# The attention edge stage on turns of four slots, with an adding gather for the target rows

## What was changed

`attention_edges` is rewritten on the scheme of `edge_layer`: turns of four slots, one semaphore for each event (`past` waits for the event of a slot), pay rows and gathered rows in four buffers, all scratch in two. The source rows are gathered into `feat`; the target rows are then gathered onto the same bytes with `compute_op=ALU.add`, once the slot's source rows have landed. The tables keep 160 columns instead of 224 (the two repeated components are gone, with the VectorE copies that made them). VectorE forms all products of vector and y1 in one operation (`outer`, 1152 elements a partition) and takes dot and cross product from its parts. ScalarE scales by y0, and takes the copies out of PSUM. The path s*y1 of the first product goes through TensorE before y1 is applied: `m1` has 352 columns in place of 480 and three transposes a group in place of four. TensorE runs the first product of slot j and the second of slot j-1 as one row of eight units, with the radial product of slot j+2 ahead of the last. SyncE stores the results, which ScalarE did.

The core of the diff; the old body of `attention_edges` stands above, and lines that only name tiles and semaphores are left out:

```diff
-WRAP = CS + 5 * CV
...
-def outer_steps(dve, st, out, xs, xv, y, y0, w, tmp, cross, fresh, scaled=None):
...
-    tab_w = WRAP if layer == 1 else D
+    tab_w = D
...
-            def wrap(g):
...
-                    dve.tensor_copy(out[n][:, tiles, D:], out[n][:, tiles, CS:CS + 2 * CV]).then_inc(cells, 1)
...
+def attention_edges(nc, d, s, wt):
...
+        pay = [sb(f"pay{b}", [P, G, WD]) for b in range(4)]
+        feat = [sb(f"feat{b}", [P, G, D]) for b in range(4)]
+        scaled = two("scaled", [P, G, D])
+        m1, m2 = two("m1", [P, G, 352]), two("m2", [P, G, 480])
+        pairs1, pairs2 = two("pairs1", [P, G, 3, 96]), two("pairs2", [P, G, 3, 96])
+        PRODUCT, GATE, LOGIT, M2 = 11, 3, 4, 7
...
         @block.gpsimd
         def _(pool):
+            def source(j):
+                past(pool, product_steps, j - 4, PRODUCT)
+                loaded(pool, j)
+                for g in range(G):
+                    pool.indirect_dma_start(out=feat[j.mod(4)][:, g, :], out_offset=None, in_=d.table2s,
+                                            in_offset=bass.IndirectOffsetOnAxis(
+                                                ap=pay[j.mod(4)][:, g, 1:2].bitcast(I32), axis=0)
+                                            ).then_inc(source_in[j.mod(4)], 16)
+            def target(j):
+                pool.wait_ge(source_in[j.mod(4)], Turn(j.n // 4 * 4, j.r).times(4 * G, 16 * G))
+                for g in range(G):
+                    pool.indirect_dma_start(out=feat[j.mod(4)][:, g, :], out_offset=None, in_=d.table2d,
+                                            in_offset=bass.IndirectOffsetOnAxis(
+                                                ap=pay[j.mod(4)][:, g, 30:31].bitcast(I32), axis=0),
+                                            bounds_check=NPAD - 1, oob_is_err=True, compute_op=ALU.add
+                                            ).then_inc(target_in[j.mod(4)], 16)
+            def step(j):
+                if (j + 1).real():
+                    source(j + 1)
+                if j.real():
+                    target(j)
+            turns(pool, step, 1, 0)
         @block.scalar
...
+            def copy_m(j, g):
+                past(act, m_turned, j - 1, G, g + 1)
+                act.activation(m_t[g % 2][0:96, 0:P], m_ps[g % 2][0:96, 0:P], ACT.Copy).then_inc(m_copied, 1)
+                act.activation(m_t[g % 2][:, P:3 * P], m_ps[g % 2][:, P:3 * P], ACT.Copy).then_inc(m_copied, 1)
...
+            def take(j):
+                b = j.mod(2)
+                past(act, mixed, j)
+                act.activation(vec_a[b][:, :, :], a_ps, ACT.Copy).then_inc(taken, 1)
+                yield
+                act.activation(lin[b][:, :, :], mix_ps[:, :, 0:CS], ACT.Copy).then_inc(taken, 1)
+                yield
+                act.activation(sig[b][:, :, :], mix_ps[:, :, CS:CS + 96], ACT.Sigmoid).then_inc(taken, 1)
+                yield
+                past(act, m2_turned, j - 2, G)
+                past(act, taken, j, 3)
                 for g in range(G):
+                    act.activation(m2[b][:, g, 0:CS], sig[b][:, g, 0:CS], ACT.Copy, scale=y0_of(j, g)
+                                   ).then_inc(gate_scaled, 1)
+            def scale_vectors(j, chunks):
+                b = j.mod(2)
+                past(act, gate_steps, j, GATE)
+                for g in chunks:
+                    to = m2[b][:, g, 96:].rearrange("p (i c) -> p i c", i=3)[:, :, CS:CS + CV]
+                    act.activation(to, vv[b][:, g, :, :], ACT.Copy, scale=y0_of(j, g)).then_inc(vec_scaled, 1)
...
+            def scale_feat(j, chunks):
+                b = j.mod(2)
+                fetched(act, j)
+                past(act, product_steps, j - 2, PRODUCT)
+                for g in chunks:
+                    act.activation(scaled[b][:, g, :], feat[j.mod(4)][:, g, :], ACT.Copy, scale=y0_of(j, g)
+                                   ).then_inc(scaled_made, 1)
+            def step(j):
+                if (j + 2).real():
+                    copy_attr(j + 2)
+                for g in range(G):
+                    if j.real():
+                        copy_m(j, g)
+                    if (j - 1).real() and g < 2:
+                        scale_vectors(j - 1, (2 * g, 2 * g + 1))
+                if (j + 2).real():
+                    scale_feat(j + 2, (0, 1))
+                parts = take(j) if j.real() else iter(())
+                for g in range(G):
+                    if (j - 1).real():
+                        copy_m2(j - 1, g)
+                    next(parts, None)
+                    if (j + 2).real() and g < 2:
+                        scale_feat(j + 2, (2 + g,))
+                if (j - 1).real():
+                    copy_value(j - 1)
+            turns(act, step, 2, 1)
         @block.tensor
...
+            def radial(j):
+                past(pe, at_copied, j)
+                past(pe, product_steps, j - 1, PRODUCT)
                 for g in range(G):
                     mm = pe.matmul(w_ps[:, g, 0:224], at_in[:, :], wt["rbf"][:, 224 * g:224 * (g + 1)], start=True,
                                    stop=True, skip_group_check=True)
+                mm.then_inc(w_made, 1)
...
+            def mix_first(j, g):
+                mt = m_t[g % 2]
+                if g == 0:
+                    past(pe, gate_steps, j - 1, GATE)
+                    past(pe, value_made, j - 2, 2)
+                past(pe, m_copied, j - 1, 2 * G, 2 * g + 2)
+                pe.matmul(mix_ps[:, g, 0:D], mt[0:96, 0:P], wt["first_s"], start=True, stop=True, skip_group_check=True)
+                pe.matmul(a_ps[:, g, :], mt[0:64, P:2 * P], wt["first_v"][0:64, :], start=True, stop=True,
+                          skip_group_check=True)
+                pe.matmul(mix_ps[:, g, D:D + CV], mt[64:128, P:2 * P], wt["first_v"][64:128, :], start=True, stop=True,
+                          skip_group_check=True)
+                mm = pe.matmul(mix_ps[:, g, D + CV:D + 3 * CV], mt[:, 2 * P:3 * P], wt["first_bx"], start=True, stop=True,
+                               skip_group_check=True)
+                if g == G - 1:
+                    mm.then_inc(mixed, 1)
...
+            def step(j):
+                if (j + 2).real():
+                    turn(j + 2)
+                units = [(turn_first, mix_first, j, g) for g in range(G) if j.real()]
+                units += [(turn_second, mix_second, j - 1, g) for g in range(G) if (j - 1).real()]
+                for n, (turned_by, mixed_by, i, g) in enumerate(units):
+                    turned_by(i, g)
+                    if n > 0:
+                        before = units[n - 1]
+                        before[1](before[2], before[3])
+                if (j + 2).real():
+                    radial(j + 2)
+                if units:
+                    last = units[-1]
+                    last[1](last[2], last[3])
+            turns(pe, step, 2, 1)
         @block.vector
+            def outer(st, pairs, v, j):
+                return st.did(dve.tensor_tensor(pairs, spread(v, 2, 3), spread(y_of(j), 3, 96), ALU.mult))
+            def of_pair(pairs, b, a):
+                return pairs[:, :, b, CV * a:CV * (a + 1)]
+            def product(j):
+                b = j.mod(2)
+                st = Steps(dve, product_steps)
+                st.base = j.times(PRODUCT)
+                past(dve, m_turned, j - 2, G)
+                loaded(dve, j)
+                fetched(dve, j)
+                pairs, xs, sc, m = pairs1[b][:, :, :, :], feat[j.mod(4)][:, :, 0:CS], scaled[b], m1[b]
+                bx = m[:, :, 160:].rearrange("p g (i c) -> p g i c", i=3)
+                w = w_ps
+                at1 = outer(st, pairs, feat[j.mod(4)][:, :, CS:], j)
+                past(dve, w_made, j)
+                st.did(dve.tensor_tensor(m[:, :, 96:160], w[:, :, CS:2 * CS], xs, ALU.mult))
+                st.wait(at1)
+                at2 = st.did(dve.tensor_tensor(sum2[b][:, :, :], of_pair(pairs, 0, 0), of_pair(pairs, 1, 1), ALU.add))
+                for i in range(3):
+                    a, c = (i + 1) % 3, (i + 2) % 3
+                    at3 = st.did(dve.tensor_tensor(crossed[b][:, :, i, :], of_pair(pairs, c, a), of_pair(pairs, a, c),
+                                                   ALU.subtract))
+                st.wait(at2)
+                at4 = st.did(dve.tensor_tensor(dot[b][:, :, :], sum2[b][:, :, :], of_pair(pairs, 2, 2), ALU.add))
+                past(dve, scaled_made, j, G)
+                st.did(dve.tensor_tensor(m[:, :, 0:CS], w[:, :, 0:CS], sc[:, :, 0:CS], ALU.mult))
+                st.did(dve.tensor_tensor(bx[:, :, :, 0:CV], spread(w[:, :, 128:160], 2, 3),
+                                         sc[:, :, CS:].rearrange("p g (i c) -> p g i c", i=3), ALU.mult))
+                st.wait(at4)
+                st.did(dve.tensor_tensor(bx[:, :, :, CV:2 * CV], spread(w[:, :, 192:224], 2, 3), crossed[b][:, :, :, :],
+                                         ALU.mult))
```

(182 more changed lines are left out.)

215 lines of the change are left out of this document (35 added, 180 removed).

## What the kernel has to compute

```python
# per edge e with nodes src, dst; s: 64 scalars, v: 32 vectors of 3; y0, y1 from edge_attr_4
s = (xn_s @ Ws_src)[src] + (xn_s @ Ws_dst)[dst]
v = (xn_v @ Wv_src)[src] + (xn_v @ Wv_dst)[dst]
w = rbf @ W_rbf                                  # 224 weights of the edge, in five parts
ts, tv = _cg_tp(s, v, y0, y1, *parts(w))         # y0*s, v.y1 | s*y1, v*y0, v x y1
logit = sum(alpha_dot * leaky_relu(ts @ W_alpha))        # 4 heads
val_s, val_v = ts @ Ws_val, tv @ Wv_val
gate = sigmoid(val_s @ Wg)
val_s, val_v = sigmoid(val_s), gate * val_v
ts2, tv2 = _cg_tp(val_s, val_v, y0, y1, w2)
value = heads(ts2 @ Ws_vlin, tv2 @ Wv_vlin)
# then a softmax of logit over the edges of each dst, and the sum of value by it
...
```

## The kernel as it stood

| what | value |
|---|---|
| time, median of 2 runs | 6687.41 us (6669.1 to 6705.72) |
| the profiled execution's own time | 6685.52 us |
| its span | 6683.7 us |
| its mean granted TensorE clock | 0.91 |
| busy: PE, PEld | 5262.3 us (79%), 3981.1 us (60%) |
| busy: DVE, ACT, POOL | 5127.3 us (77%), 2438.6 us (36%), 3693.2 us (55%) |
| software DMA queue (gathers and scatters) | 283.14 MB, 20.6% of 16 engines |

### One profiled run, no edit

The page is one execution under the profiler, slowest core; times in us unless marked ns, Lnnn a source line. Parts: engine busy times, 40 slices in busy tenths (PEclk is TensorE's granted clock), DMA queues, the critical chain, the costliest instruction groups (busy, mean ns, idle before and its releaser), DMA issues. The chain is left out here.

```text
span 6683.7 us, 115797 instructions
## 1 busy us (share of the span) xinstructions
PE 5262.3 (79%) x27971; PEld 3981.1 (60%) x27971; DVE 5127.3 (77%) x16105; ACT 2438.6 (36%) x7499; POOL 3693.2 (55%) x3603
## 2 busy tenths in 40 slices
PE   2767676649999788886888888888888846688886
PEld 2544444435555655555788887888788845555555
DVE  5866666628888399985888888888888867679996
ACT  0111111128998433333333333333333322233332
POOL 0277777756776277771544444454454413257773
PEclk9999999999999799997888888888888866689998
DMA  4133333325556244452332333332232434434444
GB/s 190 45 98 92 92 96 89 97 71 130 132 132 128 67 111 112 111 105 75 83 78 76 76 78 79 75 78 77 78 79 75 69 85 118 108 89 112 113 112 82
DMA packets 542761, 633.98 MB, mean 95 GB/s; under 512 B 248790, under 2 KB 422646, under 8 KB 540390
## 3 DMA queue, kind: packets, MB, share of 16 engines
q0 software_dynamic: 160448, 283.14, 20.6%
q1 hardware_dynamic: 345382, 306.79, 15.4%
q10 hardware_dynamic: 36864, 43.27, 1.9%
HBM read 441.83 MB, written 199.61 MB: 96 GB/s over the span
## 5 line engine op out<-in xcount | busy, mean ns | idle before, releaser
L702 POOL DMA_INDIRECT l_nodes<-table,l_pay x1536 | 1523.0, 992 | 746.7 <-issue 405.0
L790 PE MATMUL pair<-l_msg,l_hot 128*128 128x384 f32 (+1 forms) x3072 | 1213.1, 540 | 180.4 <-DVE l_msg L860 154.2
L726 ACT ACTIVATE l_scaled<-l_nodes,l_pay 128x160 f32<-128x160 f32 x2560 | 858.1, 415 | 901.9 <-DMA l_nodes<-table,l_pay 680.8
L1392 POOL DMA_INDIRECT att_there<-table2s,att_pay x512 | 532.8, 1041 | 1034.4 <-DVE att_m L576 787.6
L790 PEld LDWEIGHTS pair<-l_msg,l_hot 128*128 128x128 f32 x3072 | 580.0, 199 | 615.1 <-issue 431.5
L443 PE MATMUL pair<-now,place_hot_t 26*128 26x128 f32 x1664 | 658.2, 497 | 0.0
L1410 ACT ACTIVATE att_m_t<-pair 96x128 f32<-96x128 f32 x1024 | 279.2, 273 | 954.1 <-PE pair L1486 954.1
L1392 POOL DMA_INDIRECT att_here<-table2d,att_pay x512 | 539.9, 1054 | 156.0 <-issue 156.0
L524 POOL DMA_INDIRECT sorted_s<-place_pay,sorted_row x416 | 413.6, 994 | 310.5 <-issue 310.5
L1486 PE MATMUL pair<-ident,att_m 128*128 128x128 f32 x3072 | 555.1, 298 | 0.0
L423 ACT ACTIVATE now<-pair 26x128 f32<-26x128 f32 x832 | 222.2, 267 | 889.9 <-PE pair L441 888.6
(11 more groups left out here) (340 smaller groups left out, 11454.3 us busy)
## 6 DMA issues: line engine op xcount, KB each, us to landing
krow<-keyrow SPq DMA_DIRECT2D x104, 512.0 KB, 5.3
agg<-l_acc SPq DMA_DIRECT2D x256, 192.0 KB
value<-att_value ACTq DMA_DIRECT2D x128, 320.0 KB
sum_value<-value SPq DMA_DIRECT2D x128, 320.0 KB
agg<-l_acc SPq DMA_DIRECT2D x128, 240.0 KB
l_nodes<-table,l_pay POOLq DMA_INDIRECT x1536
sorted_s<-fill SPq DMA_DIRECT2D x8, 2208.0 KB
l_pay<-sorted_s SPq DMA_DIRECT2D x128, 138.0 KB
```

The costliest lines, as they stand in the source:

```text
L702: pool.indirect_dma_start(out=nodes[b][:, g, :], out_offset=None, in_=table, in_offset=bass.IndirectOffsetOnAxis(ap=pay[b][:, g, 1:2].bitc ...
L726: act.activation(scaled[j.mod(2)][:, g, i, :], nodes[b][:, g, :], ACT.Copy, scale=y).then_inc(scaled_made, 1)
L790: mm = pe.matmul(sum_ps[j.mod(2)], hot[j.mod(2)][:, g, :], msg[j.mod(2)][:, g, :], start=(g == 0), stop=(g == G - 1))
L1392: pool.indirect_dma_start(out=rows[:, g, :], out_offset=None, in_=table, in_offset=bass.IndirectOffsetOnAxis(ap=pay[b][:, g, at:at + 1].bi ...
```

## Timing with the edit

Run time went up by 31.7%.

The changed kernel takes 8809.02 us (median of 2 runs, 8805.3 to 8812.75) against 6687.41 us: 1.3173 times as long, 95% interval 1.3111 to 1.3236. The profiled execution has a span of 8803.4 us.

A forecast was written before the change was run, and what follows sets the result against it. TensorE was to bound the attention edge stage at about 13.0 us a slot instead of 16.98; over 128 slots 509 us go, shorter table rows and a longer pipeline start offsetting each other: 6180 us, range 6040 to 6380.

The forecast's parts named there:

- VectorE's work: Attention edge stage: the shorter list of VectorE operations takes 11.9 us a slot, overlapped some 10.6, where 14.4 was busy before.
- ScalarE's work: Attention edge stage: ScalarE, at 6.5 us a slot, takes on twelve small scalings, an estimated 3.3 us, and some copies.
- GpSimd's eight gathers: Attention edge stage: GpSimd still issues eight gathers a slot, each 1.05 us and 0.3 us of issue: 10.8 us.
- The rest hidden by buffers four deep: Attention edge stage: TensorE bounds at about 13.0 us a slot, and buffers four deep hide the rest.
- TensorE at 12.9 us a slot: Attention edge stage: from 14.7 us, four transposes fewer save 0.4 and half the radial product's 2.8 us saves 1.4.
- The way to the other side: Attention edge gathers: adding ones holding GpSimd or DMA over twice as long make 18.5 us a slot, near 6880 us; slower 0.08.

## Review

### Why the prediction failed

The prediction was 6180 us and a faster kernel; it took 8809.02 us. Two of its steps failed: the overlap between the engines, which is the main cause, and TensorE's term. Step by step:

**VectorE's work: right.** Forecast were 10.6 us a slot after 14.4. The slot has 25 VectorE instructions; with the cycle cut by GpSimd's order, 215 of them were busy 85.55 us, 9.9 us a slot, and the outer product of 1152 elements took 1.35 us, as estimated from smaller ones. (The listed operations add up to 11.7 us and not to the 11.9 that was carried on; nothing hangs on it.)

**ScalarE's work: about right.** 6.5 us and 3.3 us of scalings were forecast, and some copies; the slot has 34 ScalarE instructions, and with the cycle cut by GpSimd's order 281 of them in 81.74 us make 9.9 us.

**GpSimd's eight gathers: too low, but not the cause.** Forecast were 10.8 us a slot. An adding gather holds GpSimd for 1.56 us and a plain one 0.97, with 0.3 us of issue: 12.5 us.

**"The rest hidden by buffers four deep": the step that failed, and the main cause of the slowdown.** The prediction counted buffers and each engine's work, and not the order in which the programs use them. GpSimd queues the adding gathers of slot j+2 behind the source gathers of j+3; those need the edge row of j+3, whose buffer is held until the last scaling of slot j-1; and ScalarE waits for the rows of j+2 ahead of the gates of j, on which the next such scaling depends. Four buffers ahead come down to a chain that has to go round once for every slot: 33.62 us a slot in place of 16.98. Cut at either of two links it lets go. With only the two gathers' order swapped the kernel took 7539.4 us; with only a second copy of the edge rows, and so an earlier release and load of the first, 7523.0 us, about 1286 us of the 2122 lost. Both keep every adding gather and the low clock (0.51 and 0.52).

Why the target rows could fall behind at all: an adding gather must wait until the source rows lie in the buffer, so the program puts another slot's gathers in between. The Trainium skill (DMA: Bandwidth & Descriptors, Rules for kernel authors) says of an accumulating DMA that it reads its destination and writes it later with nothing holding the bytes in between, and tells to wait for the earlier DMA's semaphore; the kernel does so, and no run here shows what happens without the wait.

**TensorE at 12.9 us a slot: the second step that failed.** The radial product was to take 1.4 us, half of its time before, once it stood between other matmuls, and all else to keep its time. It takes 3.3 us a slot. With the cycle cut, TensorE is busy 189.54 of 200 us and needs 22.5 us a slot, since its granted clock there is 0.52, the lower level (1.2 GHz) nearly all the time. In the kernel before it was 0.53 over the radial product and 1.00 over the 13 us behind it. Doing the radial product twice, with the edge rows released early, brought the clock to 0.80 and the kernel from 7523.0 to 6872.5 us, although TensorE had more to do. So some 860 us of the loss, what is left above 6661.5 us with the cycle cut, go with the low clock, and 650 of them came back. The Trainium skill (TensorE: Matmul & The Clock Gate, Part 1) has "the default state is throttled, and activity releases the throttle"; the doubled product agrees (0.52 to 0.80), while the engine that was 95% busy without it stayed at 0.52. Why the narrow matmuls keep a high clock in one kernel and not in the other is left open; the pairs of matmuls of 64 rows are ruled out (made 128 rows high, 7557.1 us at 0.51).

At the full clock the amount of work was forecast about right. Where the doubled product kept the clock at 1.00, three slots took 15.37 us each and TensorE was busy 39.81 of 44.00 us, 13.9 us a slot; without the second product, half of 3.27 us, that is an estimated 12.3. With all 128 slots at 15.37 us in place of 23.71 the kernel would take near 6460 us, less than before the change: an estimate, and no run kept the clock up through the stage.

The low clock does not account for the first part. With the cycle left in, the doubled radial product raised the clock from 0.50 to 0.65 and the kernel took 8894.4 us; as that product lies in the cycle itself, this alone does not settle it. But of the 34.0 us of one turn 16.9 pass with the load, the gathers and their landing, which hold no work of TensorE. Even if a full clock halved all the rest, an estimated 25 us a slot would remain, 8 above the old period.

**The way to the other side had the right sign and the wrong mechanism.** It put the danger in adding gathers of over twice the time. They hold GpSimd 1.5 to 1.6 times as long as a plain one, and made plain, with the order and all waits as they are, the kernel still took 8397.9 us: the adding is worth 3.1 us a slot of the 16.6 lost.

### What to carry to other kernels

Before the work of the engines is summed, follow one buffer from its release to its next release, through the program order of each engine as well as its waits, and count how many slots the ring spans; its length over that number is a floor for the period, whatever the busy shares say. A gather that has to wait for another one's data gets a place in the queue, and that place can tie it to a later slot. And a term of TensorE taken from a trace holds at the clock of that trace: a new order of the same matmuls can have another.

### What the runs showed of the hardware

- An indirect DMA that adds 128 rows of 160 floats onto SBUF held GpSimd for 1555 ns (median of 512), the same gather without the add for 1016 ns. From issue to landing it took 3.4 us against 2.6 (medians).
- Some adding gathers took longer: with the order swapped, minimum, median and maximum were 1539, 1578 and 3237 ns, and VectorE worked beside the long ones (2.67 us from 4503.90, 3.23 us from 4506.87). In the changed kernel as it is, where VectorE stood idle beside them in the part read (3300 to 5400 us), the longest of 512 took 1599 ns. The cause was not tried.
- With the edge rows released early TensorE was busy for 95% of a steady 200 us at a granted clock of 0.52; four more matmuls of 224 columns a slot raised it to 0.80 and shortened the slot from 23.7 to 18.4 us. The clock rose at the end of these eight matmuls, which took 5.92 us at a clock of 0.54 (from 4516.41) and 3.27 us where it stood at 1.00 (from 4653.89).
